# The second expert FFN's combination: plain scatter into six rows per token, summed at the end, in place of scatter with addition

### Which function is being tuned?

```python
x = x + 0.5 * _L0_ffn_ref(_layernorm(x), ...)
x = x + _L0_attn_ref(_layernorm(x), ...)
x = x + 0.5 * _L0_ffn_ref(_layernorm(x), ...)

def _L0_ffn_ref(x, w_gate, w_shared_up, w_shared_down, w_up, w_down):
    TOPK = 6; CAP = 128                       # E = 64 experts
    ...
    shared = _silu(g_s) * y_s @ w_shared_down
    scores = _sigmoid(x_flat @ w_gate)
    _, topk_idx = jax.lax.top_k(scores, TOPK)
    w = ...                                   # the six scores over their sum
    pos = ...                                 # place of the token in its expert's list
    valid = pos < CAP
    x_disp = zeros((E, CAP, C)).at[flat_e, pos].set(x_flat[token_ids], mode='drop')
    up = einsum('ecd,edh->ech', x_disp, w_up)
    g_r, v_r = split(up, 2)
    out_r = einsum('ech,ehd->ecd', _silu(g_r) * v_r, w_down)
    y_ts = where(valid, out_r[flat_e, pos_c], 0.0)
    routed = (y_ts.reshape(N, TOPK, C) * w[:, :, None]).sum(axis=1)
    return shared + routed
```

### What does the change do?

The addition in DRAM is gone. A table `ytab` has six rows for each token, next to 8,192 rows for empty slots. Each scattered token takes along its six sorted slot keys and the number of the first of its six rows; at a slot, VectorE counts how many of the keys are higher than the slot's own, adds that rank to the row's number, and so gets a row that no other slot writes (an empty slot writes its own spare row). GpSimd then scatters without addition into `ytab` and no scatter waits for an earlier one. At the end 16 loads bring in the six rows of 128 tokens each (768 KB a load, 7 buffers), four VectorE operations add them to the residual, which stays in `X`, and six stores write the result. During the attention, 16 clears of `ytab`'s token rows (768 KB each) stand where 12 clears and the residual's stores and loads of `acc` stood. A row of `table` grows from 321 to 329 numbers.

```diff
-META = E + 1
-ROW = C + META
+ROW = C + E + 8 + 1
 SLOTS = E * CAP
 OVER = TOPK * N
 TABLE = OVER + SLOTS
 YROWS = P + SLOTS
 BIG = 2.0 ** 15
 PICKS = 2 * TOPK
-DUMP = N + P
+YTAB = SLOTS + TOPK * N
 HALF = NT // 2
-ACCS = EG
-PARTS = ((0, 2), (2, 6), (6, 10), (10, 14), (14, NT))
+RING = 7
+STORES = ((0, 4), (4, 8), (8, 12), (12, 14), (14, 15), (15, NT))
...
+        own_key = sb("own_key", [P, E, 1])
+        own_slot = sb("own_slot", [P, E])
...
+        flat_rows = rows[:].rearrange("p t c -> p (t c)")
+        ybuf = [m.rearrange("p (k c) -> p k c", c=C) for m in (
+            [flat_rows[:, TOPK * C * n:TOPK * C * (n + 1)] for n in range(3)] +
+            [comb_flat[:, TOPK * C * n:TOPK * C * (n + 1)] for n in range(2)] +
+            [ysb_both[:].rearrange("p u e c -> p (u e c)")[:, 0:TOPK * C],
+             xdT_both[:].rearrange("p u c s -> p (u c s)")[:, 0:TOPK * C]])]
...
-            def clear_acc(r, c):
-                part_ = acc[r][4 * P * c:min(4 * P * (c + 1), DUMP), :].rearrange("(t p) c -> p t c", p=P)
-                sp.dma_start(part_, zeros.to_broadcast(list(part_.shape))).then_inc(acc_set[r], 16)
+            def clear_y(t):
+                sp.dma_start(ytab_t[t], zeros.to_broadcast([P, TOPK, C])).then_inc(ytab_set, 16)
...
-                sp.wait_ge(x_shared, HALF + 1)
-                sp.dma_start(acc_t[0][:, EARLY:, :], X[:, EARLY:, :]).then_inc(acc_set[0], 16)
...
-                for r in range(ACCS):
-                    sp.wait_ge(acc_done[r], ADDS)
-                for c, (t0, t1) in enumerate(PARTS):
-                    tiles = slice(t0, t1)
-                    sp.dma_start(X[:, tiles, :], acc_t[0][:, tiles, :]).then_inc(fin_loaded[c], 16)
-                    sp.dma_start(fin[:, tiles, :], acc_t[1][:, tiles, :]).then_inc(fin_loaded[c], 16)
-                    if c >= 2:
-                        sp.wait_ge(summed, c - 1)
-                    for src, dst in ((acc_t[2], fin2), (acc_t[3], fin3)):
-                        sp.dma_start(dst[c % 2][:, 0:t1 - t0, :], src[:, tiles, :]).then_inc(fin_loaded[c], 16)
+                for u in range(2):
+                    sp.wait_ge(yA_out[u], 16 * NG)
+                    sp.wait_ge(yB_out[u], 16 * NG)
+                for t in range(NT):
+                    if t >= RING:
+                        sp.wait_ge(summed, t - RING + 1)
+                    sp.dma_start(ybuf[t % RING], ytab_t[t]).then_inc(y_loaded[t % RING], 16)
+
+            def store_out():
+                for t0, t1 in STORES:
+                    sp.wait_ge(summed, t1)
+                    sp.dma_start(out_t[:, t0:t1, :], X[:, t0:t1, :]).then_inc(stored, 16)
+                sp.wait_ge(stored, 16 * len(STORES))
...
-                def store_pair(c):
-                    sp.wait_ge(pair_added, c + 1)
-                    sp.dma_start(acc_t[0][:, 2 * c:2 * c + 2, :], X[:, 2 * c:2 * c + 2, :]).then_inc(acc_set[0], 16)
...
-                    for n in range(max(0, ACC_CLEARS * (b - 1)), min(ACC_CLEARS * b, (ACCS - 1) * ZPARTS)):
-                        clear_acc(1 + n // ZPARTS, n % ZPARTS)
-                store_pair(EARLY // 2 - 2)
-                store_pair(EARLY // 2 - 1)
+                    for t in range(max(0, Y_CLEARS * (b - 1)), min(Y_CLEARS * b, NT)):
+                        clear_y(t)
...
+                for m, base in ((own_key[:, :, 0], int(BIG)), (own_slot[:], 0)):
+                    g.iota(m, [[CAP, E]], base=base, channel_multiplier=1,
+                           allow_small_or_imprecise_dtypes=True).then_inc(ids_set, 1)
...
-                for r in range(ACCS):
-                    pool.wait_ge(acc_set[r], 16 * ZPARTS if r else SET0)
+                    scatter(t, last_rows[:, t - EARLY, :])
+                pool.wait_ge(ytab_set, 16 * NT)
                 for n in range(E):
                     gi, e = n // EG, n % EG
                     if e == 0:
@@ -556,11 +546,9 @@
                         pool.wait_ge(ya_ready, gi + NG + 1)
                     if e == 2:
                         pool.wait_ge(yb_ready, gi + NG + 1)
-                    if gi > 0:
-                        pool.wait_ge(acc_done[e], 16 * gi)
-                    g.indirect_dma_start(out=acc[e][:, :], out_offset=bass.IndirectOffsetOnAxis(IDX[:, n:n + 1], 0),
-                                         in_=ysb[gi % 2][:, e, :], in_offset=None, compute_op=ALU.add)\
-                     .then_inc(acc_done[e], 16)
+                    g.indirect_dma_start(out=ytab[:, :], out_offset=bass.IndirectOffsetOnAxis(IDX[:, n:n + 1], 0),
+                                         in_=ysb[gi % 2][:, e, :], in_offset=None)\
+                     .then_inc((yA_out if e < 2 else yB_out)[gi % 2], 16)
...
-                g.iota(rowp[c % 2][:, :, ROW - 1], [[P, 2]], base=2 * P * c, channel_multiplier=1,
+                g.iota(rowp[c % 2][:, :, ROW - 1], [[TOPK * P, 2]], base=SLOTS + 2 * TOPK * P * c, channel_multiplier=TOPK,
...
-                            act.wait_ge(acc_done[0], i * 32 + (16 * u - 16))
-                            act.wait_ge(acc_done[1], i * 32 + (16 * u - 16))
+                            act.wait_ge(yA_out[u], i * 32)
...
-                        v.tensor_copy(IDX[:, bass.ds(EG * gi, EG)], xg[u][:, :, ROW - 1]).then_inc(idx_ready, 1)
+                        own.link(v.tensor_tensor(higher[:], xg[u][:, :, C + E:C + E + TOPK],
+                                                 own_key[:, bass.ds(EG * gi, EG), :].to_broadcast([P, EG, TOPK]), ALU.is_gt))
+                        own.link(v.reduce_sum(rank[:], higher[:], AX.X))
+                        own.link(v.tensor_tensor(rank[:], rank[:], xg[u][:, :, ROW - 1], ALU.add))
+                        v.tensor_tensor(IDX[:, bass.ds(EG * gi, EG)], rank[:], own_slot[:, bass.ds(EG * gi, EG)], ALU.max)\
+                         .then_inc(idx_ready, 1)
...
-                for c, (t0, t1) in enumerate(PARTS):
-                    dve.wait_ge(fin_loaded[c], 16 * ACCS)
-                    own.mark(v.tensor_tensor(X[:, t0:t1, :], X[:, t0:t1, :], fin[:, t0:t1, :], ALU.add))
-                    f2, f3 = (m[c % 2][:, 0:t1 - t0, :] for m in (fin2, fin3))
-                    own.link(v.tensor_tensor(f2, f2, f3, ALU.add))
-                    v.tensor_tensor(X[:, t0:t1, :], X[:, t0:t1, :], f2, ALU.add).then_inc(summed, 1)
+                half = TOPK // 2
+                for t in range(NT):
+                    y, x = ybuf[t % RING], X[:, t, :]
+                    dve.wait_ge(y_loaded[t % RING], 16 * (t // RING + 1))
+                    own.link(v.tensor_tensor(y[:, 0:half, :], y[:, 0:half, :], y[:, half:, :], ALU.add))
+                    own.mark(v.tensor_tensor(x, x, y[:, 0, :], ALU.add))
+                    own.link(v.tensor_tensor(y[:, 1, :], y[:, 1, :], y[:, 2, :], ALU.add))
+                    v.tensor_tensor(x, x, y[:, 1, :], ALU.add).then_inc(summed, 1)
...
+                keys = rowp[u][:, :, C + E:ROW - 1]
+                own.mark(v.max(keys[:, 0, :], keyp[:, 0, :]))
+                own.link(v.max(keys[:, 1, :], keyp[:, 1, :]))
+                over_pair(c, keys, pair_slot)
```

More of the change, by code:

```diff
@@ L99, in loop, with program @@
         self.base, self.n = total + (end - start) * per, 0
-def program(nc, x_in, w_tok, w_shared_down, w_up, w_down, w_q, w_k, w_v, w_o, memories, norms, gate, thirds, out, table, xtab, yslot, acc):
+def program(nc, x_in, w_tok, w_shared_down, w_up, w_down, w_q, w_k, w_v, w_o, memories, norms, gate, thirds, out, table, xtab, yslot, ytab):
     ctx = ExitStack()
@@ L137, in program @@
         shift = sb("shift", [P, NT])
-        rows = sb("rows", [P, NT, ROW])
+        rows = sb("rows", [P, NT, C + E])
+        last_rows = rows[:].rearrange("p t c -> p (t c)")[:, NT * C:NT * C + 2 * ROW].rearrange("p (t c) -> p t c", c=ROW)
         xT = sb("xT", [P, 2, CC * P])
@@ L143, in program @@
         rec8p = sb("rec8p", [P, 2, TOPK])
+        higher = sb("higher", [P, EG, TOPK])
+        rank = sb("rank", [P, EG])
         tg = [sb(f"tg{u}", [P, 2, HS]) for u in range(2)]
@@ L267, in program @@
         y_psum, ya_ready, yb_ready = sem("y_psum"), sem("ya_ready"), sem("yb_ready")
-        acc_set = [sem(f"acc_set{r}") for r in range(ACCS)]
-        acc_done = [sem(f"acc_done{r}") for r in range(ACCS)]
-        fin_loaded = [sem(f"fin_loaded{c}") for c in range(len(PARTS))]
+        ytab_set = sem("ytab_set")
+        yA_out, yB_out = [sem("yA_out0"), sem("yA_out1")], [sem("yB_out0"), sem("yB_out1")]
+        y_loaded = [sem(f"y_loaded{n}") for n in range(RING)]
         summed, stored = sem("summed"), sem("stored")
@@ L294, in program @@
             sem("mix_ready"), sem("mixT_psum"), sem("mixT_ready"), sem("wo_psum"), sem("wo_used"))
-        ZPARTS = NT // 4 + 1
-        SET0 = 16 * HALF
         XPARTS = ((0, 4), (4, 10), (10, NT))
-        ADDS = 16 * NG
-        TABLE_EARLY, TABLE_LATE, ACC_CLEARS = 4, 2, 3
+        TABLE_EARLY, TABLE_LATE, Y_CLEARS = 4, 2, 3
         WARM = 24
@@ L313, in _ @@
```

(73 more changed lines are left out.)

### What did one profiled run look like?

The page is one execution under the profiler, slowest core; times in us unless marked ns, Lnnn a source line. Parts: engine busy times, 40 slices in busy tenths (PEclk is TensorE's granted clock), DMA queues, the critical chain, the costliest instruction groups (busy, mean ns, idle before and its releaser), DMA issues.

```text
span 769.5 us, 11904 instructions
## 1 busy us (share of the span) xinstructions
PE 548.7 (71%) x3727; PEld 416.2 (54%) x3761; DVE 412.1 (54%) x1290; ACT 292.7 (38%) x681; POOL 376.2 (49%) x384
## 2 busy tenths in 40 slices
PE   3665899990557979899898989999750888776100
PEld 3553888970345646667475756665530777664100
DVE  5864344544437576968687776775540433331015
ACT  3562234330234645556474646555310232231000
POOL 6104777405662324165665613232576088888810
PEclk9876799995658999999999999999955999997555
DMA  9972477632596955468667571731233698886689
GB/s 347 371 248 78 137 234 233 202 125 75 145 273 127 304 111 157 95 129 249 138 205 159 185 137 57 164 76 61 83 138 129 206 171 159 151 141 68 71 239 324
DMA packets 90090, 128.98 MB, mean 168 GB/s; under 512 B 9472, under 2 KB 77888, under 8 KB 89664
## 3 DMA queue, kind: packets, MB, share of 16 engines
q1 hardware_dynamic: 68544, 81.22, 37.7%
q0 software_dynamic: 21504, 47.26, 26.2%
HBM read 65.31 MB, written 63.13 MB: 167 GB/s over the span
## 4 chain that ended last, share of the span: by engine, by line
PE 35%; POOL 18%; DVE 18%; issue 14%; DMA 7%; ACT 5%; SPq 1%; another core or an unknown queue 0%; POOLq 0%; ACTq 0%; DVEq 0%
POOL acc L561 8%; PE bank L1686 8%; POOL xg L518 4%; POOL table L496 4%; PE bank L1542 4%; PE bank L1555 4%; PE bank L1639 3%; PE bank L1532 2%; PE bank L1352 2%; DVE negmax L1111 2%; PE bank L1474 2%; DMA xdT<-acc 2%; PE bank L1491 2%; DVE comb L1096 1%; DVE st L881 1%
## 5 line engine op out<-in xcount | busy, mean ns | idle before, releaser
L758 ACT ACTIVATE Pr<-bank,negmax 128x128 f32<-128x128 f32 (+1 forms) x256 | 90.6, 422 | 152.5 <-DVE negmax L1111 152.4
L561 POOL DMA_INDIRECT acc<-ysb,IDX x64 | 99.4, 1554 | 39.8 <-DVE IDX L1023 20.6
L530 POOL DMA_INDIRECT comb<-yslot,slot x96 | 92.6, 965 | 51.4 <-issue 28.2
L496 POOL DMA_INDIRECT table<-xg,slot x84 | 83.9, 999 | 46.8 <-issue 24.1
L518 POOL DMA_INDIRECT xg<-xtab,IDX x64 | 61.7, 964 | 64.5 <-DVE IDX L1014 44.8
L1491 PE MATMUL bank<-wdn,comb 128*128 (+1 forms) x256 | 69.8, 420 | 29.0 <-DVE ysb L1055 27.5
L1111 DVE TENSOR_REDUCE negmax<-bank 128x2 f32<-128x512 f32 (+1 forms) x96 | 65.7, 685 | 26.2 <-PE bank L1535 15.2
L1542 PE MATMUL bank<-ident,Pr 128*128 128x128 f32 x384 | 60.6, 281 | 21.2 <-ACT Pr L758 19.8
L1491 PEld LDWEIGHTS bank<-wdn,comb 128*128 128x128 f32 x256 | 50.2, 206 | 38.1 <-issue 29.7
L1055 DVE COPY ysb<-bank 128x512 f32<-128x512 f32 x32 | 22.1, 692 | 82.3 <-DMA acc<-ysb,IDX 70.9
L1686 PE MATMUL bank<-mems,rest_sigma 128*128 128x512 f32 x128 | 63.9, 623 | 2.4 <-ACT V L785 2.4
(11 more groups left out here) (259 smaller groups left out, 1028.3 us busy)
## 6 DMA issues: line engine op xcount, KB each, us to landing
table<-zrow SPq DMA_DIRECT2D x8, 1284.0 KB, 13.2
xg<-table SPq DMA_DIRECT2D x16, 642.0 KB, 5.0
yslot<-ysb SPq DMA_DIRECT2D x16, 512.0 KB, 3.6
thirds<-part SPq DMA_DIRECT2D x48, 128.0 KB
rows<-thirds SPq DMA_DIRECT2D x48, 128.0 KB, 4.5
acc<-zrow SPq DMA_DIRECT2D x12, 512.0 KB, 11.7
wup<-w_up SPq DMA_DIRECT2D x1, 4096.0 KB, 18.1
ysb<-thirds SPq DMA_DIRECT2D x24, 128.0 KB
```

The costliest lines, as they stand in the source:

```text
L496: g.indirect_dma_start(out=table[:, :], out_offset=bass.IndirectOffsetOnAxis(slot[:, t, k:k + 1], 0), in_=rows_, in_offset=None).then_inc( ...
L530: g.indirect_dma_start(out=comb[:, t, k, :], out_offset=None, in_=yslot[:, :], in_offset=bass.IndirectOffsetOnAxis(slot[:, 2 * b + t, k:k ...
L561: g.indirect_dma_start(out=acc[e][:, :], out_offset=bass.IndirectOffsetOnAxis(IDX[:, n:n + 1], 0), in_=ysb[gi % 2][:, e, :], in_offset=Non ...
L758: last = a.activation(Pr[n % 2][:, w * i:w * i + w], bank[n % 2][:, w * i:w * i + w], ACT.Exp, bias=negmax[n % 2][:, i:i + 1])
```

### How fast was the old version?

| | |
|---|---|
| time, median of 3 runs | 772.69 us (771.6 to 775.92) |
| profiled execution: its time, its span | 771.28 us, 769.5 us |
| GpSimd busy; its scatters of L561, x64 | 376.2 us; 99.4 us, 1,554 ns each |
| TensorE busy | 548.7 us |
| VectorE busy | 412.1 us |
| DMA traffic | 128.98 MB, mean 168 GB/s |
| loads of `acc` at the end | 4 arrays x 2 MB |

### What was expected?

The prediction took GpSimd's issuing of scatters to bound the kernel where the change acts. From 772.7 us it took 35.5 us off for plain scatters and added 11 us for the longer end: 748 us, 8 times in 10 between 738 and 760.

### What happened to the run time?

The kernel now needs 4.0% less time.

| | before | after |
|---|---|---|
| time, median | 774.16 us (4 runs, 771.6 to 775.92) | 743.65 us (4 runs, 740.34 to 746.68) |
| ratio, 95% interval | | 0.960 (0.9557 to 0.9642) |
| span of the profiled execution | 769.5 us | 738.7 us |
| first scatter of results to last landing | 614.9 to 735.8: 120.9 us | 615.4 to 698.2: 82.8 us |
| last landing to end of span | 33.7 us | 40.5 us |

The kernel became faster by 4%. The stage of the scatters lost 38.1 us and began 0.5 us later; the end grew by 6.8 us. Together these are -30.8 us, the whole difference of the two spans; what lies ahead of the stage moved its start by 0.5 us only.

The account below looks back on a forecast made before the run.

Parts of the forecast that it names:

- The longer end: After the last landing: 4.2 MB more loads at 336 GB/s are 12.5 us, taken as 11 us.
- the last landing: End of the scatter stage: last scatter lands at about 700 us, 35.5 us less, with 3.8 us for its landing.
- What bounds the stage: Scatter stage: GpSimd issuing scatters, about 1.86 us from start to start, is the limit, not TensorE.
- The rival: Scatter stage: writing the rows, not the addition, sets the 1.86 us; about 785 us, chance of slower 0.04.
- The price of a plain scatter: Scatter stage: plain scatters follow each other every 1.27 us, as those into the table do.
- The tie with TensorE: Scatter stage: four plain scatters make 5.1 us a group, against about 5.0 us of TensorE matmuls.
- The start: First scatter of results: starts at 615.5 us, as the rank costs VectorE some small operations ahead of it.
- the correction for longer pieces: Loads at the end: larger pieces per row may load a little faster, so 11 us instead of 12.5 us.
- VectorE's share in the end: End: sums, estimated at 2.3 us a tile, hide under loads of just over that, but for the last.
- Off the path: Attention: clears move 12.6 MB instead of about 10 MB cleared and stored, off the path.
- What the waits were worth: Scatter stage: the change removes the wait for the scatter of the group before; given no size of its own.

### Why was the prediction right, and the sizes that were off?

The prediction was 748 us, between 738 and 760; 743.65 us were measured. The main cause of the gain is that a scatter without addition keeps GpSimd for 0.97 us instead of 1.55 us, so that the 64 scatters follow each other every 1.28 instead of 1.86 us. With the addition alone put back into the changed kernel it took 782.4 us with the spacing back at 1.86 us; with the addition alone taken out of the kernel before, that one took 737.0 us with a spacing of 1.34 us. The longer end gives back 6.8 us. Two sizes of the forecast were off, both to the long side: the end by 4.2 us and the last landing by 2.1 us. The median before, 774.2 us where the forecast started from 772.7, hid 1.5 us of that.

**What bounds the stage.** It was said that GpSimd's issue of scatters is the limit, not TensorE. Right: before the change 62 of 64 scatters started 0.3 us after the one before ended, while VectorE's copies into `ysb` waited 70.9 us for them. The rival, that writing the rows and not adding to them sets the 1.86 us, fell with the addition put back alone: same rows, same bytes, nothing waiting, 1.86 us again.

The Trainium skill's page "DMA: Bandwidth & Descriptors", section "SWDGE vs HWDGE vs iDMA", has accumulation only on DMAs issued by GpSimd, whose processors write the descriptors in software. What accumulation costs there is shown by the traces: 1,551 to 1,604 ns of GpSimd for each adding scatter and 965 to 974 ns for each plain one. In the kernel before, the adding one kept its length while the DMA engines' busy share fell from 0.89 (640 to 680 us) to 0.68 (680 to 732 us). Why GpSimd's instruction is longer with the addition is not shown: it goes in three times the packets, 144 against 48, but takes 1.6 times as long.

**The price of a plain scatter.** It was read off another stage of the same kernel, the scatters into the table: 1.27 us from start to start; measured, 1.28 us. The tie with TensorE was seen too: 4.82 us of matmuls a group against 5.1 us of scatters. So a still cheaper scatter could give this stage little more, by an estimate 16 groups of 0.28 us, 4.5 us.

**The start.** 615.5 us was predicted, 615.4 us measured. The three operations that count the rank take 0.17 to 0.18 us each for a group; VectorE was busy for 39.0 of the stage's 82.8 us, and the start of the scatters did not show them.

**The last landing.** It was put at 700 us and came at 698.2 us. The landing was sized by that of an adding scatter, 3.8 us from its start, with the last instruction's 1.0 us counted beside it, though the 3.8 us include it. A plain one landed 2.40 us after its start. The last landing thus came 37.6 us earlier than before, where 35.5 us were forecast.

**The longer end: the term that was mis-sized.** 4.2 MB more to load were priced at 336 GB/s, 12.5 us, and lowered to 11 us for longer pieces; the end grew by 6.8 us, from 33.7 to 40.5 us. The 336 GB/s were given as the rate of the whole old end, but they are that of 14 us of it: its mean was 311 GB/s (10.49 MB in 33.7 us), and its loads alone ran at 353 GB/s over 10 us. The sense of the correction for longer pieces was right and its size too small. A token's six rows lie next to each other, so a load moves 6 KB from one place, and the loads ran at 423 GB/s. With the six rows put 2,048 rows apart, so that the pieces are 1 KB as in the kernel before, same bytes and same sums, they ran at 348 GB/s, and the end took 44.4 us. That is 10.7 us more than before, so even with short pieces the 12.5 us were too much; that it comes near the 11 us is chance, as these were meant for long pieces.

The Trainium skill's page "DMA: Bandwidth & Descriptors", section "Bandwidth", gives 425 GB/s for a load of 16 MB issued by GpSimd on one core with its neighbour idle, and about 358 GB/s for each core when both of a pair stream. The traces of this one-core kernel agree with the first figure, with loads issued by SyncE: 421 to 423 GB/s over 12 us. No run here has two cores loading.

**VectorE's share in the end.** It was said that four sums of about 2.3 us a tile hide under the loads but for the last. This step failed, by a small margin: a tile's 0.79 MB at 423 GB/s load in 1.9 us, where 2.3 us were assumed, and the sums took VectorE 2.12 us a tile. After the first tile VectorE waited for no load, and the chain of waits of the end runs over VectorE. It cost little: with half of the sum left out the end was 38.1 us, 2.4 us shorter.

**Off the path.** It was said that the clears of 12.6 MB in the attention cost nothing. They cost nothing that the end shows. What they replace was 15 clears, not 12, and eight stores of the residual, 8.8 MB in all. The stage's 38.1 us and its 0.5 us later start, and the end's 6.8 us, already make up the 30.8 us between the spans.

**What the waits were worth.** Taking out the waits for the group before gave nothing by itself as long as scatters were long. With the addition alone taken out of the kernel before, 19 scatters waited, 9.3 us in all by the profile, about 4 us in the spacing. That variant, with a median of 737.0 us, was faster than the change's 743.7 us, as its end is the short one (32.7 us); but it overwrites rows that it should add to.

### What carries over to other kernels?

Price a scatter with addition by itself: here it kept GpSimd 1.6 times as long (1.55 against 0.97 us, and 1.86 against 1.28 us from start to start) and took 3.2 times the DMA engine time of a plain one of the same bytes, and rows of one's own with a sum at the end were cheaper although 4.2 MB more had to be loaded. Where another stage of the same kernel holds the plain form of an instruction, its spacing from start to start is the best estimate of the new one. When loads are added, lay out what is loaded together in one run, and size the term by rows with the same length of run, not by the rate of the loads that go. Where two times are said to hide under each other and lie within a tenth, as 2.3 and 2.3 us a tile did here, expect that either may set the end.

### What did the runs show of the hardware that was not expected?

- An adding scatter of 128 rows of 1 KB went in 144 packets, a plain one in 48, with the same bytes counted; it took 18.0 us of engine time summed over the 16 DMA engines, a plain one 5.7 us. It landed 3.8 us after its start, a plain one 2.4 us, both at the quiet end of the stage.
- Loads in pieces of 6 KB a row ran at 421 to 423 GB/s, the same bytes in pieces of 1 KB at 348 GB/s; other loads in pieces of 1 KB, in the kernel before, ran at 353 GB/s.
